# Group 0's rotation shared between VectorE and GpSimd, in two parts: three vectors first, then two

**Profiler page.** How to read it: one execution, slowest core, us unless ns; L and a number is a source line. 1 busy time by engine, 2 the same in 40 slices (tenths; PEclk the granted TensorE clock), 3 DMA queues, 4 the chain that set the end, 5 groups by cost and what they waited for, 6 DMA issues and landing times.

```text
span 562.1 us, 9765 instructions
## 1 busy us (share of the span) xinstructions
PE 545.5 (97%) x3708; PEld 490.1 (87%) x3708; DVE 382.5 (68%) x780; ACT 323.5 (58%) x624; POOL 284.2 (51%) x172
## 2 busy tenths in 40 slices
PE   3799999999999999999999999999999999999998
PEld 2567889898999989899899989999899998889897
DVE  6985897677766776766666677666667766665423
ACT  4657557576575737557554755757465564636341
POOL 4799918648093562918457390845729093000000
PEclk9989999999999999999999999999999999999999
DMA  7021210100010000100001000100001010010000
GB/s 210 19 59 39 57 37 2 21 20 19 20 37 21 3 19 20 39 21 13 17 11 39 20 20 20 20 25 15 20 19 39 20 21 17 3 39 1 21 1 19
DMA packets 11166, 15.25 MB, mean 27 GB/s; under 512 B 1424, under 2 KB 8368, under 8 KB 11120
## 3 DMA queue, kind: packets, MB, share of 16 engines
q1 hardware_dynamic: 11120, 14.63, 11.3%
HBM read 5.05 MB, written 1.05 MB: 11 GB/s over the span
## 4 chain that ended last, share of the span: by engine, by line
PE 93%; DVE 3%; ACT 2%; issue 1%; DMA 0%; POOL 0%; DVEq 0%; POOLq 0%
PE pv_ps L782 37%; PE score_ps L768 11%; PE score_ps L769 10%; PE max_ps L723 10%; PE scratch_ps L696 8%; PE scratch_ps L702 2%; PE scratch_ps L899 2%; PE scratch_ps L910 2%; PE scratch_ps L704 2%; PE scratch_ps L703 2%; PE scratch_ps L803 1%; PE scratch_ps L804 1%; PE scratch_ps L805 1%; PE max_ps L731 1%; PE score_ps L811 1%
## 5 line engine op out<-in xcount | busy, mean ns | idle before, releaser
L782 PEld LDWEIGHTS pv_ps<-v_one,probs 128*128 128x128 f32 x2016 | 264.0, 191 | 22.2 <-issue 1.3
L782 PE MATMUL pv_ps<-v_one,probs 128*128 128x65 f32 x2016 | 252.5, 268 | 0.0
L1021 DVE TENSOR_REDUCE neg_max<-max_ps 128x1 f32<-128x512 f32 x256 | 173.1, 685 | 70.6 <-PE max_ps L723 64.8
L558 ACT ACTIVATE probs<-score_ps 128x512 f32<-128x512 f32 x256 | 152.3, 595 | 118.8 <-PE score_ps L769 114.9
L768 PE MATMUL score_ps<-q_split,k_hi 128*128 128x512 f32 x256 | 121.0, 472 | 0.0
L769 PE MATMUL score_ps<-q_hi,k_lo 65*128 65x512 f32 x256 | 101.3, 396 | 0.0
L723 PE MATMUL max_ps<-k_hi,q_split 128*128 128x512 f32 x237 | 94.4, 401 | 0.9 <-DVE neg_max L1021 0.8
L463 POOL TENSOR_TENSOR rotated<-raw 128x1280 f32<-128x1280 f32 x12 | 28.3, 2361 | 108.5 <-ACT v_one L524 108.5
L1014 DVE TENSOR_TENSOR q_split<-scratch_ps,q_hi 64x512 fp32r<-64x512 f32 x62 | 42.7, 689 | 19.8 <-ACT q_hi L538 19.3
L723 PEld LDWEIGHTS max_ps<-k_hi,q_split 128*128 128x128 f32 x237 | 44.7, 190 | 12.1 <-DVE neg_max L1021 2.3
L471 POOL TENSOR_TENSOR rms_rs<-sum_eps,minus_half 128x20 f32<-128x20 f32 x15 | 53.2, 3544 | 1.2
(11 more groups left out here) (136 smaller groups left out, 667.6 us busy)
## 6 DMA issues: line engine op xcount, KB each, us to landing
q_split<-q_hi SPq DMA_DIRECT2D x32, 256.0 KB, 3.0
out_tok<-x SPq DMA_DIRECT2D x5, 256.0 KB, 3.3
out<-out_tok SPq DMA_DIRECT2D x3, 256.0 KB, 3.6
xn_t<-w_proj SPq DMA_DIRECT2D x1, 576.0 KB, 5.9
h<-x SPq DMA_DIRECT2D x2, 256.0 KB, 3.2
o_tok<-wo SPq DMA_DIRECT2D x1, 512.0 KB, 3.4
q_hi<-max_row SPq DMA_DIRECT2D x31, 4.0 KB
o_tok<-qweights SPq DMA_DIRECT2D x1, 384.0 KB, 5.3
```

The source lines that it names most:

```text
L558: nc.scalar.activation(probs[s // NT % 2][:, s % NT, :], score_ps[s % 2][:], ACT.Exp).then_inc(exp_done, 1)
L782: last = nc.tensor.matmul(pv_ps[hd % 2][:, c * 65:(c + 1) * 65], probs[hd % 2][:, kc, c * P:(c + 1) * P], v_one[slot][:, kc, :], start=(kc ...
L1021: nc.vector.tensor_reduce(neg_max[slot][:, s:s + 1], max_ps[s % 2][:], AX.X, ALU.max, negate=True).then_inc(max_done, 1)
```

**Timings so far.**

| | before |
|---|---|
| median of three runs | 563.64 us (563.44 to 565.27) |
| profiled execution, its time | 563.88 us |
| profiled execution, its span | 562.1 us |
| TensorE products busy | 545.5 us (97%) |
| VectorE busy | 382.5 us (68%) |
| ScalarE busy | 323.5 us (58%) |
| GpSimd busy | 284.2 us (51%) |
| mean granted TensorE clock | 0.996 |

**Task.**

```python
def _rms_norm(x, w):
    var = jnp.mean(jnp.square(x), axis=-1, keepdims=True)
    return x * jax.lax.rsqrt(var + EPS) * w
...
q = (inputs @ Wq.T).reshape(b, l, H, DH)
k = (inputs @ Wk.T).reshape(b, l, KV, DH)
v = (inputs @ Wv.T).reshape(b, l, KV, DH)
q = _rms_norm(q, q_norm_w).transpose(0, 2, 1, 3)
k = _rms_norm(k, k_norm_w).transpose(0, 2, 1, 3)
...
q = jnp.concatenate([q[:, :, :1], q_img * cos + _rotate_half(q_img) * sin], axis=2)
k = jnp.concatenate([k[:, :, :1], k_img * cos + _rotate_half(k_img) * sin], axis=2)
...
scores = jnp.einsum('bhqd,bhkd->bhqk', q, k)
attn = jax.nn.softmax(scores.astype(jnp.float32), axis=-1).astype(q.dtype)
out = jnp.einsum('bhqk,bhkd->bhqd', attn, v)
...
xn = _layernorm(x, axis=-1)
x = x + _L0_attn_ref(xn, ...) + _L0_ffn_ref(xn, ...)
```

**Modification.** Group 0's five vectors are now columns in the order query heads 2 and 3, heads 0 and 1, key. VectorE rotates the last three (`FIRST`), and GpSimd the first two (`SECOND`) once VectorE's part is done. All four cosine and sine tables are built on VectorE, the cosines ahead of the split of the inputs; the low part of group 2's weights comes after the rotation. The first projections of group 2 go to the two score banks behind the first transposes, the second pair's transposes behind the maxima of head 1's first tiles, and there are fewer fillers. For group 1, GpSimd stops after the reciprocal root; VectorE does the last sum and the last product behind the sixteenth maximum of group 0, and GpSimd waits for both ahead of group 2. The slots' lists are moved accordingly.

```diff
--- before.py
+++ after.py
@@ -49,16 +49,16 @@
 MAX_TWICE_1 = (5, 6, 7)
-MAX_HI = 3
-GROUP_0 = {0: [("proj", 2, 1)], 1: [("proj", 2, 2)], 2: [("proj", 2, 3)], 3: [("proj", 3, 0)], 4: [("proj", 3, 1)],
-           5: [("proj", 3, 2)], 6: [("maxrow", 0, 1), ("turn", 1, 0)], 7: [("proj", 3, 3), ("turn", 1, 1)],
-           8: [("turn", 1, 2)], 9: [("xn_turn", 1)], 10: [("lora", 0)], 11: [("lora", 1)], 13: [("turn", 2, 0)],
+MAX_HI = 4
+GROUP_0 = {0: [("proj", 2, 2)], 1: [("proj", 2, 3)], 2: [("proj", 3, 0)], 3: [("proj", 3, 1)], 4: [("proj", 3, 2)],
+           5: [("proj", 3, 3)], 6: [("maxrow", 0, 1)], 7: [("turn", 1, 0)], 8: [("turn", 1, 1)],
+           9: [("turn", 1, 2)], 10: [("xn_turn", 1), ("lora", 0)], 11: [("lora", 1)], 13: [("turn", 2, 0)],
            14: [("maxrow", 1, 0), ("turn", 2, 1)], 15: [("turn", 2, 2)]}
 GROUP_0_MAX = {0: [(0, 6), (0, 7)], 2: [(0, 8), (0, 9)], 3: [(0, 10), (0, 11)], 4: [(0, 12), (0, 13)],
-               5: [(0, 14), (0, 15)], 8: [(1, 0), (1, 1)], 9: [(1, 2)], 10: [(1, 3)], 11: [(1, 4), (1, 5)],
+               5: [(0, 14), (0, 15)], 9: [(1, 0), (1, 1)], 10: [(1, 2), (1, 3)], 11: [(1, 4), (1, 5)],
                12: [(1, 6), (1, 7)], 13: [(1, 8)], 14: [(1, 9), (1, 10)], 15: [(1, 11), (1, 12)]}
@@ -279,7 +283,7 @@
         EARLY = [("xn_turn", 0)] + [("proj", g, t) for g in range(2) for t in range(NT)]
-        EARLY += [("proj", 2, 0), ("turn", 0, 1), ("turn", 0, 0)]
+        EARLY += [("turn", 0, 1), ("turn", 0, 0)]
         EARLY += [use for s in range(SLOTS) for use in GROUP_0.get(s, [])]
@@ -330,6 +334,9 @@
         ALL = slice(None)
+        FIRST, SECOND = slice(P, NQK), slice(0, P)
+        NF = NV - 2
+        second_cells = slice(NT * NF, NT * NV)
         block = ctx.enter_context(nc.Block())
@@ -375,8 +382,8 @@
             copy_hi(0, 0)
+            place_first(0, max_first[:])
             copy_hi(0, 1)
-            place_first(0, max_first[:])
             place_first(1, max_row[0][0:NT, :])
@@ -442,16 +449,30 @@
-            pool.wait_ge(tab_in, 16 * 2)
-            pool.wait_ge(xn_tok_ready, 1)
-            for c in range(2):
-                build_table(nc.gpsimd, 0, c)
-            for part in range(2):
-                cells = slice(part * 2 * NV, (part + 1) * 2 * NV)
+            def early_power(part, cells, done):
                 pool.wait_ge(early_half, part + 1)
                 nc.gpsimd.tensor_tensor(early_rs[:, cells], early_sum_eps[:, cells], minus_half[:, cells],
-                                        ALU.pow).then_inc(early_rms, 1)
+                                        ALU.pow).then_inc(done, 1)
+            for part in range(2):
+                early_power(part, slice(part * 2 * NF, (part + 1) * 2 * NF), early_rms)
             pool.wait_ge(tables_set, 4)
+            for t in (NT - 2, NT - 1):
+                read(pool, early["proj", 0, t])
+            pool.wait_ge(rotated_ready, 1)
+            pair = rotated[0][:, :, SECOND]
+            nc.gpsimd.tensor_tensor(pair, raw[0][:, :, SECOND], cos_w[:, :, SECOND], ALU.mult).then_inc(early_pair_step, 1)
+            for s in range(2):
+                nc.gpsimd.tensor_tensor(halves(crossed[:])[:, :, 0:2, s, :], halves(raw[0][:])[:, :, 0:2, 1 - s, :],
+                                        halves(sin_w[:])[:, :, 0:2, s, :], ALU.mult).then_inc(early_pair_step, 1)
+            pool.wait_ge(early_pair_step, 3)
+            nc.gpsimd.tensor_tensor(pair, pair, crossed[:, :, SECOND], ALU.add).then_inc(early_pair_step, 1)
+            early_power(2, second_cells, early_pair_step)
+            pool.wait_ge(early_pair_step, 5)
+            pair4 = pair.rearrange("p t (j d) -> p t j d", d=DH)
+            pair_rs = early_rs[:, second_cells].rearrange("p (t j) -> p t j", j=2)
+            nc.gpsimd.tensor_tensor(pair4, pair4, pair_rs.unsqueeze(3).to_broadcast([P, NT, 2, DH]),
+                                    ALU.mult).then_inc(early_pair_ready, 1)
@@ -469,6 +490,8 @@
                 nc.gpsimd.tensor_tensor(rms_rs[:], sum_eps[:], minus_half[:], ALU.pow).then_inc(pool_step, 1)
+                if m == 1:
+                    return
                 nc.gpsimd.tensor_tensor(dst[:], dst[:], crossed[:], ALU.add).then_inc(pool_step, 1)
@@ -496,11 +519,12 @@
-            pool.wait_ge(rotated_ready, 1)
             rotate(1, last_two(1), 1, squares_done=True)
...
             nc.gpsimd.tensor_tensor(deq_w, deq_w, scale_rep, ALU.mult).then_inc(deq, 1)
+            pool.wait_ge(pool_step, 6)
+            pool.wait_ge(rotated_ready, 2)
             rotate(2, last_two(2), 0, squares_done=True)
@@ -573,6 +597,18 @@
                     nc.scalar.activation(dst, ps, ACT.Copy).then_inc(hi_ready, 1)
+            def first_proj(t):
+                act.wait_ge(early_proj_full, t + 1)
+                if t == 0:
+                    act.wait_ge(dve_step, NT)
+                    act.wait_ge(early_pair_step, 3)
+                nc.scalar.activation(raw[0][:, t, :], score_ps[t][:, 0:NQK], ACT.Copy)
+                nc.scalar.activation(v_one[2][:, t, 0:DH], score_ps[t][:, NQK:NPROJ], ACT.Copy).then_inc(early_proj_read, 1)
+            def second_hi():
                 act.wait_ge(early_turn_full, 1)
@@ -641,10 +677,11 @@
             square(1, [early["proj", 1, t] for t in (NT - 2, NT - 1)], 1)
-            act.wait_ge(dve_step, NT)
-            copy_raw(early["proj", 2, 0], 2, 0)
             first_hi()
+            first_proj(0)
             copy_first(0, max_first[:])
+            first_proj(1)
+            second_hi()
@@ -698,16 +735,19 @@
-                ps, rows = begin(u)[:, 0:NPROJ], slice(t * P, (t + 1) * P)
+                project_to(begin(u), g, t).then_inc(scratch_full[u.bank], 1)
+            def project_to(bank, g, t):
+                ps, rows = bank[:, 0:NPROJ], slice(t * P, (t + 1) * P)
                 nc.tensor.matmul(ps, xn_hi[:, rows], w_hi[:, g, :], start=True, stop=False)
                 nc.tensor.matmul(ps, xn_hi[:, rows], w_lo[:, g, :], start=False, stop=False)
-                nc.tensor.matmul(ps, xn_lo[:, rows], w_hi[:, g, :], start=False,
-                                 stop=True).then_inc(scratch_full[u.bank], 1)
+                return nc.tensor.matmul(ps, xn_lo[:, rows], w_hi[:, g, :], start=False, stop=True)
...
                 pe.wait_ge(rotated_ready, m + 1)
-                lo = NQK - P if j == 0 else (j - 1) * P
+                lo = NQK - P if j == 0 else (2 - j) * P
                 turn4(u, lambda t: rotated[parity][:, t, lo:lo + P])
@@ -758,6 +798,7 @@
                     pe.wait_ge(hi_ready, 4)
+                    pe.wait_ge(early_proj_read, 2)
                     read(pe, early["turn", 0, 1])
@@ -819,22 +860,26 @@
                     project(early["proj", g, t], g, t)
-            pe.wait_ge(w_lo_ready, 3)
-            project(early["proj", 2, 0], 2, 0)
-            keep_busy(10, score_ps[0][:])
+            keep_busy(6, score_ps[0][:])
             for j in (1, 0):
                 turn_heads(early["turn", 0, j], 0, 0, j)
-            for t in range(NT):
-                last = nc.tensor.transpose(pv_ps[1][:, t * P:(t + 1) * P], rotated[0][:, t, P:2 * P], ident[:])
-            last.then_inc(early_turn_full, 1)
-            keep_busy(2, score_ps[0][:])
-            for s in range(NT):
-                first_max_tile(s)
-            keep_busy(3, score_ps[0][:])
+            pe.wait_ge(w_lo_ready, 3)
+            project_to(score_ps[0], 2, 0).then_inc(early_proj_full, 1)
+            first_max_tile(0)
+            first_max_tile(1)
+            project_to(score_ps[1], 2, 1).then_inc(early_proj_full, 1)
+            first_max_tile(2)
+            first_max_tile(3)
+            keep_busy(3, pv_ps[1][:])
             first_max_row(0)
...
             first_max_tile(5)
-            keep_busy(6, score_ps[1][:])
+            pe.wait_ge(early_pair_ready, 1)
+            for t in range(NT):
+                last = nc.tensor.transpose(pv_ps[1][:, t * P:(t + 1) * P], rotated[0][:, t, SECOND], ident[:])
+            last.then_inc(early_turn_full, 1)
+            pe.wait_ge(first_row_read, 1)
+            keep_busy(5, pv_ps[0][:])
@@ -1064,18 +1109,20 @@
                     dve.wait_ge(early_squared, t + 1)
-                    nc.vector.tensor_reduce(early_ss[:, t * NV:(t + 1) * NV],
-                                            early_squares[:, t, :].rearrange("p (j d) -> p j d", d=DH), AX.X,
+                    nc.vector.tensor_reduce(early_ss[:, t * NF:(t + 1) * NF],
+                                            early_squares[:, t, FIRST].rearrange("p (j d) -> p j d", d=DH), AX.X,
                                             ALU.add).then_inc(early_ss_ready, 1)
                     if t % 2 == 1:
-                        cells = slice((t - 1) * NV, (t + 1) * NV)
-                        dve.wait_ge(early_ss_ready, t + 1)
-                        nc.vector.tensor_tensor(early_sum_eps[:, cells], early_ss[:, cells], rms_eps[:, cells],
```

(50 more changed lines are left out.)

**After the run.** Change in run time: +3.7%.

The change made the kernel slower: 584.67 us (583.44 to 585.87) against 563.54 us (563.28 to 565.27), a ratio of 1.0368 with a 95% interval from 1.0334 to 1.0402. The ratios here leave out executions far above the others of the same kernel (two of four in the third experiment, four of ten in the fifth), which had a lower mean clock.

A forecast was written before the change was run, and what follows sets the result against it. TensorE was taken to bound the kernel from the first score tile on; a 3.2 us earlier start, cut to about 0.7 us by waiting for GpSimd at group 3, gave 562.9 us, range 560.8 to 565.0.

The forecast's parts named there:

- The start, in earlier steps of the prediction: Up to the first score: tables about 3 us, rotation ends about 18, transposes 19.2, first score about 28.2 us.
- What holds it back is GpSimd: Behind the first score: group 1 ready at 44.1 us delays GpSimd's groups 2 and 3, leaving about 0.7 of 3.2 us.
- The slower outcome that the prediction named: At group 3's first transposes: TensorE's clock falls in the wait and a longer GpSimd chain adds, 566 us; slower 0.13.
- GpSimd's limit on group 3: At group 3's first transposes: GpSimd has it ready about 74.1 instead of 71.4 us; TensorE arrives some 3 us earlier, waits.
- the earlier start: At the first score tile: about 3.2 us earlier, of which about 0.7 is left and carries to the end.

The follow-up runs named there:

- the third experiment: Kernel before with only VectorE's order changed: group 1's squares and group 3's weight split behind group 0's first maxima; median 578.03 us, two faster executions' ratio 1.012.
- the fifth: Changed kernel with group 3's weight split ahead of the maxima, plus fillers where TensorE waited in group 0's slots; median 566.1 us, ratio 0.9987.

**Why the prediction was wrong.**

The prediction was 562.9 us, no measurable difference; the kernel took 584.67 us, 21 us more than before.

The main cause is TensorE's clock. In the changed kernel it ran at 0.50 of full speed, its level of 1.2 GHz, from 34 to 88 us, while it had work for 53.25 of these 54 us. The span times the missing share of the mean clock gives a scale of it: 584.1 x 0.048 = 28.0 us lost against 562.1 x 0.004 = 2.2 us before, an estimate from above, since at half speed waits hide that cost time at full speed. The fall began with a wait of 2.91 us for the maxima of head 1. With only VectorE's split of group 3's weights moved out of their way the wait fell to 0.6 us, that fall was gone and the time was 571.34 us; with fillers in the wait and the maxima as late as before, it was gone too (575.31 us). With the split moved and fillers added in the later waits of the slots the time was 566.1 us, level with the kernel before.

- **The start, in earlier steps of the prediction: right.** All tables on VectorE took 3.1 us, a half of it ahead of the split of the inputs (about 3 predicted). The rotation ended at 18.53 us (18), the transposes started at 19.66 us (19.2), and the first score product at 27.77 us (28.2) instead of 31.45.
- **The step that failed: "What holds it back is GpSimd".** Behind the first score product the prediction took TensorE's way to group 3's transposes as unchanged, but for a wait for GpSimd there; that way took 68.84 us in place of 43.16. The change puts the sums of group 1's squares and the split of group 3's weights among group 0's maxima (in the diff; the words on the change leave them out). The prediction put these moves at nothing, without a reason. VectorE's split took 2.36 us in place of 0.55, since it waited for GpSimd's product that ran from 28.99 to 31.91 us. The Trainium skill, page "SBUF — State Buffer", section "SBUF: two separate sides", says that a VectorE operation with two SBUF inputs and a GpSimd operation that reads SBUF exclude each other for the whole instruction; the trace agrees, with the split's end 0.42 us behind GpSimd's. Behind the split stood 1.2 us of statistics and then the maxima, and TensorE, in order, stood still at the transpose of their row.
- **The slower outcome that the prediction named: right in kind, wrong in place and size.** It had the clock fall in a wait for GpSimd at group 3 and put the time at 566 us, with a low stretch of the kernel before as its example, which lasted some 3 us. There, fillers of 512 columns ran back to back through it. In the changed kernel only the slots' own work followed, and the clock did not come back for 54 us. With ten fillers right behind the same wait it was back at 38 us. The Trainium skill, page "TensorE: Matmul & The Clock Gate", section "HAM oscillation — how this bites in real kernels", describes the fall in a wait and the half-speed work behind it; the trace agrees on both. The same page, section "Part 1: The HAM clock gate", has sustained activity bring the clock back; here work in 53.25 of 54 us did not for that long, and the measurement decides.
- **GpSimd's limit on group 3: not shown.** With the split moved, GpSimd ended that rotation at 74.97 us, near the predicted 74.1, but TensorE reached the transposes only at 81.82 us. With the slots' later waits filled as well, group 3 was ready at 75.50 us and TensorE took it up at 75.65 without a wait: the limit was close. That execution's clock had been low from 24 to 31 us; one without this may have met the limit, which is not shown. With the split moved, leaving group 1 to GpSimd changed nothing (571.4 against 571.34 us).
- **Where the earlier start went.** With the split moved, the first score came at 27.84 us, 3.61 us earlier than before. At the first low-rank products it was level with the kernel before (54.63 against 54.70 us). Ahead of them stood two waits for maxima (0.69 and 0.61 us) and three in the slots of group 1's transposes (1.05, 0.47 and 2.12 us), where the kernel before waited 0.53 us in all from its first score to there. Behind the last of them the clock fell a second time, for 16 us. With the later waits filled, and at a mean clock of 0.999 or 1.000, the kernel took 564.67 to 566.25 us against 563.01 to 563.34 before: nothing is left of the gain.

What stays open is which of the moved uses in the slots makes the wait ahead of the low-rank products, and how much the changed order on VectorE costs alone: put into the kernel before, it made a wait of 2.92 us, and times from 567.86 to 581.68 us. Nor is it shown what makes the clock fall the second time: in that same kernel it did so at 70 us, where TensorE had not waited for 10 us.

**What to carry to other kernels.**

An earlier start of TensorE was worth nothing here, as the engines that feed it didn't follow: price each operation that a change moves in front of a result which TensorE waits for in order, and look at what GpSimd runs at that time. Read the granted clock of the stretch ahead of and behind each new wait; a wait of 2.9 us cost some 13 us here, through the work behind it. Where a wait can't be avoided, back-to-back fillers in it or right behind it can keep or restore the clock, as they did at the first wait; none of the kernels filled here became faster than the kernel before.

**What the runs showed of the hardware that was not expected.**

The clock stayed at 0.50 over 54 us in which TensorE had work for 53.25 us, and, with the weight split moved, over 16 us in which it had work for all 16. In these two kernels it came back at about 88 and 71 us, both times around group 0's fifteenth slot, though the falls lie 21 us apart; with only VectorE's order changed in the kernel before, it came back at 60 us. Ten products of 512 columns right behind the first wait brought it back within 4.2 us of the wait's end. So to be at work without a gap did not by itself bring it back in these kernels; what did is not shown.

Not every fall lies in a wait: with VectorE's order changed alone, the clock fell at 70 us, behind 10 us in which TensorE had work for all 10. Whether it falls differs between executions of one kernel: with both places filled, six of ten had a mean clock of 0.993 to 1.000, and four of 0.978 or 0.979; of the kernel before, beside them, nine of twelve had 0.994 to 1.000, and three 0.981 to 0.985.
